# Sends of rows spread over the passes of a routed expert layer

**Profiler page.** How to read it: one execution, slowest core, us unless ns; L and a number is a source line. 1 busy time by engine, 2 the same in 40 slices (tenths; PEclk the granted TensorE clock), 3 DMA queues, 4 the chain that set the end, 5 groups by cost and what they waited for, 6 DMA issues and landing times.

```text
span 2326.3 us, 66168 instructions
## 1 busy us (share of the span) xinstructions
PE 2093.9 (90%) x27363; PEld 1733.5 (75%) x27363; DVE 1563.6 (67%) x3426; ACT 1268.0 (55%) x3517; POOL 981.1 (42%) x1119
## 2 busy tenths in 40 slices
PE   5899999999998999965999599999987799999997
PEld 4688888887875888844998366666665687888886
DVE  5877677767543666546774476665784587888886
ACT  4645554554324777622555376766754255666664
POOL 2443334333323444322787443420117767343333
PEclk9999999999999999966999799999998799999998
DMA  4101100111103000011452300000003376777674
GB/s 141 37 12 39 39 30 12 39 37 37 39 3 121 11 20 20 15 69 46 118 128 44 87 2 2 2 30 2 2 2 121 124 243 195 173 172 177 159 176 92
DMA packets 115724, 163.88 MB, mean 70 GB/s; under 512 B 31968, under 2 KB 92000, under 8 KB 114016
## 3 DMA queue, kind: packets, MB, share of 16 engines
q1 hardware_dynamic: 89024, 119.27, 16.5%
q0 software_dynamic: 26400, 40.39, 8.9%
HBM read 116.39 MB, written 43.23 MB: 69 GB/s over the span
## 4 chain that ended last, share of the span: by engine, by line
PE 63%; DVE 14%; issue 9%; POOL 8%; ACT 4%; DMA 3%; SPq 0%; POOLq 0%; DVEq 0%; ACTq 0%
PE bank L3110 9%; PE bank L1935 7%; PE bank L834 4%; PE bank L1522 4%; POOL blocks L501 3%; PE bank L924 3%; PE bank L934 3%; PE bank L938 3%; PE bank L1603 2%; DVE a_acc L1037 2%; PE bank L2342 2%; DVE f_Y L3273 2%; PE bank L1587 2%; PE bank L1570 1%; PE bank L2366 1%
## 5 line engine op out<-in xcount | busy, mean ns | idle before, releaser
L3353 POOL DMA_INDIRECT out<-f_Y,f_id x98 | 166.1, 1695 | 230.0 <-DVE f_Y L3273 147.0
L1037 DVE SCALAR_TENSOR_TENSOR a_acc<-a_praw,a_convw,a_acc 128x256 f32<-128x256 f32 x345 | 197.9, 580 | 10.2 <-ACT a_acc L1182 1.9
L3110 PE MATMUL bank<-f_exT,f_wp 128*128 128x512 f32 (+1 forms) x840 | 180.3, 362 | 4.2 <-DVE f_Hp L3254 2.7
L1120 DVE COPY_PREDICATED wa<-masks,bank 128x512 f32<-128x512 uint8 x128 | 93.4, 733 | 102.2 <-PE bank L938 102.1
L3110 PEld LDWEIGHTS bank<-f_exT,f_wp 128*128 128x128 f32 x840 | 138.9, 188 | 27.6 <-DVE f_Hp L3254 4.0
L501 POOL DMA_INDIRECT blocks<-wa,wd x128 | 131.9, 1030 | 39.7 <-issue 39.4
L834 PE MATMUL bank<-XT,wa 128*128 128x256 f32 x512 | 146.4, 415 | 0.0
L304 POOL TENSOR_SCALAR rs<-mv 128x2 f32<-128x2 f32 x42 | 10.6, 253 | 284.6 <-DVE mv L285 284.0
L1748 POOL TENSOR_TENSOR b_P<-b_P,b_rec 128x616 f32<-128x616 f32 x64 | 77.7, 1215 | 117.0 <-DVE b_rec L1657 117.0
L3273 DVE SCALAR_TENSOR_TENSOR f_Y<-bank,f_wsel,f_Y 128x256 f32<-128x256 f32 x294 | 122.5, 474 | 0.4 <-PE bank L3110 0.3
L1258 ACT ACTIVATE wa<-bank 128x256 f32<-128x256 f32 x160 | 59.4, 386 | 106.8 <-PE bank L924 105.8
(11 more groups left out here) (474 smaller groups left out, 6222.1 us busy)
## 6 DMA issues: line engine op xcount, KB each, us to landing
wa<-in_f_w SPq DMA_DIRECT2D x118, 384.0 KB, 4.0
wa<-in_c_w SPq DMA_DIRECT2D x64, 256.0 KB, 3.6
f_ex<-blocks SPq DMA_DIRECT2D x20, 584.0 KB, 5.2
wb<-grown SPq DMA_DIRECT2D x4, 1536.0 KB, 7.5
a_KQg<-grown SPq DMA_DIRECT2D x4, 1536.0 KB, 7.4
a_E<-decays SPq DMA_DIRECT2D x16, 256.0 KB, 4.0
f_ex<-blocks SPq DMA_DIRECT2D x9, 292.0 KB, 3.9
X<-in_x SPq DMA_DIRECT2D x4, 512.0 KB, 5.3
```

The costliest lines, as they stand in the source:

```text
L1037: i = v.e.scalar_tensor_tensor(A_, praw[:, c, :, j:j + BT_], convw[:, c, j:j + 1], A_, ALU.mult, ALU.add)
L1120: i = v.e.copy_predicated(xx[c % 2], masks[:, l].unsqueeze(2).broadcast_to([P, 2, H, R]), b.ap.rearrange("p (w h r) -> p w h r", w=2, h=H))
L3110: i = t.e.matmul(out_, lhsT[x], rhs[y], start=n == 0 and first, stop=n == 2 and last_, skip_group_check=True)
L3353: g.e.indirect_dma_start(out_rows, bass.IndirectOffsetOnAxis(ido[t % 4][:, m:m + 1], 0), Y[t % 2][:, m, :], None, bounds_check=B * T - 1, ...
```

**Old kernel.**

- time of the kernel before, median of 3: 2339.89 us
- profiled execution: its time, its span: 2328.12 us, 2326.3 us
- TensorE (PE) busy: 2093.9 us, 90%
- VectorE (DVE) busy: 1563.6 us, 67%
- ScalarE (ACT) busy: 1268.0 us, 55%
- GpSimd (POOL) busy: 981.1 us, 42%
- sends, line L501, 128 of them: 131.9 us busy, mean 1030 ns
- scatters, line L3353, 98 of them: 166.1 us busy, mean 1695 ns
- TensorE busy in 2000 to 2300 us: 296 of 300 us

**Task.**

```python
topk_idx, topk_w = _gate(x, gate_w, gate_bias)          # 8 of 32 experts, from 2 of 4 groups
g = jnp.einsum('th,eih->eti', x, expert_gate)
u = jnp.einsum('th,eih->eti', x, expert_up)
outs = jnp.einsum('eti,ehi->eth', jax.nn.silu(g) * u, expert_down)
outs_t = jnp.transpose(outs, (1, 0, 2))
gathered = jnp.take_along_axis(outs_t, topk_idx[:, :, None], axis=1)
final = (gathered * topk_w[:, :, None]).sum(1)
shared = _mlp(residuals, shared_gate, shared_up, shared_down)
return final.reshape(orig_shape) + shared               # x is 2048 x 256, I = 128
```

**Patch.** The 28 sends of the first half that are left for the last stage no longer stand at its start: ten go out two a pass in passes 0 to 4. At pass 5 only the late sends of blocks 0 and 1 follow (16 instead of 32). The other 66 go out three a pass in passes 6 to 27, by block, where before the late sends of blocks 4 to 7 stood eight at a time behind the fourth scatter of tiles 0 to 3. Ahead of each group GpSimd waits for the product of gate and up of the pass before (`hidden`).

```diff
+        EARLY, MORE = 2, 3
         SENT_AHEAD = 4 * (2 * NT + 3 - 26)
...
             late_sends = [("send", n, b) for b in range(NB4) for n in range(NTH, NT)]
-            order = [("stat", "F", last)] + sends[SENT_AHEAD:] + [("norm", "F", last)]
+            order = [("stat", "F", last), ("norm", "F", last)]
+            early, left = sends[SENT_AHEAD:SENT_AHEAD + EARLY * 5], sends[SENT_AHEAD + EARLY * 5:]
+            left = [s for b in range(2, NB4) for s in left + late_sends if s[2] == b]
+            turns_to_send = {p: early[p * EARLY:(p + 1) * EARLY] for p in range(5)}
+            for p in range(6, NP):
+                n = 3 if p < 14 else MORE
+                turns_to_send[p], left = left[:n], left[n:]
             for p in range(NP + LAG + 6):
                 order += at_pass.get(p, [])
                 if p == 5:
-                    order += [s for s in late_sends if s[2] < 4]
+                    order += [s for s in late_sends if s[2] < 2]
+                if turns_to_send.get(p):
+                    order += [("pass", p - 1)] * (p > 0) + turns_to_send[p]
...
                 if 0 <= t < NTILE and j < slots[t] // P:
                     order += [("scatter", t, j)]
-                    if j == 3:
-                        order += [s for s in late_sends if s[2] == t + 4]
...
                     elif what == "send":
                         send(g, s)
+                    elif what == "pass":
+                        g.wait_ge(hidden.sem, hidden.at[s[1],])
```

**Forecast.** It took GpSimd's in-order queue to bound the last stage, its scatters holding up TensorE through the Y copies: 18 us lost less 4 us of rows waits, +14 us, hence 2352 us, range 2342 to 2361.

**Effect.** The kernel now needs 0.6% more time.

The kernel after takes 2351.97 us (median of 16 runs, 2345.34 to 2359.23) against 2337.58 us (16 runs, 2325.08 to 2345.64) for the kernel before. The ratio is 1.006, with a 95% interval of 1.0045 to 1.0076: slower by 10.5 to 17.8 us.

A forecast was written before the change was run, and what follows sets the result against it.

The forecast's parts named there:

- 28 more sends: GpSimd's queue, last stage: 18 early sends and 10 of blocks 6 and 7 come ahead of tile 2's last scatter.
- about 23 us later: Tile 2's last scatter on GpSimd, issued by 1936.95 before, would end about 23 us later, at 1960.
- held at the first down products of tile 4: TensorE waits there for a bank, free near 1967 but wanted about 1948.79; partly already at tiles 2 and 3.
- The way that it named to the other side: Banks and scatters' slack absorb the lag, only rows waits vanish: about 2334 us; faster by over 0.2% had 0.12.
- about 4 us of the waits: Turns of tiles 6 and 7 waited 2.14 and 1.94 us for rows; earlier sends remove about 4 us.
- little would be won back after 2000 us: Last stage after 2000 us: TensorE is 98% busy, so little of the loss is recovered.
- added 6 us: Landing of tile 2's last scatter: 6 us, from 4 to 8 us, taken with ScalarE's copy before the bank frees.
- 18 us after TensorE wanted it: Bank of tile 4's first down product frees near 1967: 18 us lost, partly already at tiles 2 and 3.
- the forecast had 36: GpSimd's queue: the 28 sends ahead of tile 2's last scatter, at 1.28 us each, take 36 us.
- not 10: GpSimd before the first scatter: of 13.30 us idle, about 10 us are filled by the moved sends.
- not 3: GpSimd's late sends would start some 3 us earlier than before.
- its own sum of 14 us: Whole kernel: 18 us lost at the down products less 4 us of rows waits gives +14 us.

**Why the kernel became slower, and the prediction right.**

**The main cause.** GpSimd runs sends and scatters in one queue, in program order. The change takes 18 sends out of a stretch in which GpSimd is otherwise idle (18.14 and 2.44 us of idle time stand there now), and puts three sends ahead of each of the scatters of tiles 0 to 2. The last scatter of tile 2 then ends 99.9 us behind the start of tile 0's first product, not 77.1 us. ScalarE's first copy into a Y buffer must wait until such scatters have landed, the banks of the down products wait for the copy, and TensorE stops three times, for 4.28, 3.97 and 4.24 us, 12.5 us together. With a third Y buffer, and all sends and scatters in their places, the three waits vanished, and the stretch from tile 0's first product to tile 7's second one fell from 128.7 to 118.4 us (117.3 before the change).

**What the prediction had right.** It forecast 2352 us, and 2351.97 us was measured.

- It said that 28 more sends would stand between the first late send and tile 2's last scatter, and that this scatter would end about 23 us later. The traces have 76 sends there and not 48, and 99.9 - 77.1 = 22.8 us.
- It said that TensorE would be held at the first down products of tile 4, and partly already at tiles 2 and 3, by the copies into Y. The waits are there, one at each of the three tiles. The way that it named to the other side, that banks and scatters absorb the lag, did not happen.
- It said that about 4 us of the waits of 2.14 and 1.94 us for the rows of tiles 6 and 7 could go. Both went.
- It said that little would be won back after 2000 us. Behind tile 7's second product both kernels take 349.2 us.

**What was off.** The largest error is in how long a scatter takes to land. The forecast added 6 us, out of times of 4 to 8 us that count from a scatter's start, to the end of tile 2's last scatter, and the copy, and so had the bank of tile 4's first down product come free 18 us after TensorE wanted it. The scatter landed 4.04 us after its start, which is 2.5 us after its end, and TensorE went on 1976.81 - 1873.42 = 103.4 us behind tile 0's first product, where before the change it was at this place after 89.8 us: 13.6 us late and not 18. Against this, the forecast had no term for the slower clock behind a stop. The half product that was held up took 1.65 us and the product behind it 4.53 us instead of 2.96, so TensorE was 15.8 us late ahead of the turn of tile 6. The two waits for rows that had gone, 4.1 us, and small differences bring this to the 11.4 us of the whole stretch, where the forecast had 14.

The 23 us for the scatter came out with three errors that cancel. From the first late send to the end of that scatter GpSimd took 125.7 us and not 100.9, and its 13.30 us of idle time had shrunk to 0.30, so the 28 sends took 37.8 us, where the forecast had 36; of the idle time 13.0 us were filled and not 10; and the late sends started 1.9 us earlier and not 3. The last of these varies between executions: against the kernel before with a third Y buffer, whose sends stand in the same order, it is 3.3 us.

Counted by waits, the stretch lost 12.5 us in the three stops, 4.7 us in the three slower products behind them and 0.7 us in the half product, 17.9 us together. It gained 6.5 us: the waits for rows before were 7.7 us in all, with 1.61, 1.16 and 0.84 us at tiles 1, 2 and 5 that the forecast had left out, and after the change 0.6 us of them are left and TensorE waits 0.6 us for VectorE at the turn of tile 2.

The medians differ by 14.4 us, with an interval of 10.5 to 17.8 us that holds both 11.4 and 14. That the forecast met the median to a tenth of a microsecond is luck: its own sum of 14 us on the 2339.89 us then known for the kernel before gives 2354 us, it took 2352 without a term for the difference, and the median of 16 runs of the kernel before is 2337.58 us.

**Which part costs.** With the 28 early sends back at the start and only the late ones three a pass, the stretch took 125.9 us, 8.6 us more than before the change. With the late sends placed as before and only the early ones spread, it took 124.4 us, 7.1 us more. Both parts together cost 11.4 us and not 15.7 us. This is one lag of one queue, and TensorE pays it where it meets it: at the copies into Y in the one case (3.22 and 3.91 us), mainly at the rows of tile 4 in the other (10.86 us, after 1.38 us at a copy).

**What did not cost.** With the waits for passes taken out of GpSimd's queue the stretch took 129.0 us, with three stops at copies into Y as in the kernel after and a fourth of 0.49 us: the waits pace nothing in the part of the queue that matters, as GpSimd reaches them late. With a third Y buffer in the kernel before, the stretch took 117.6 us: the wait for Y was no limit there. The profiled execution of the kernel after was 13.6 us later at tile 0's first product, and that is no cost of the change either: the last stage had begun 15.0 us later, ahead of every send that was moved. What made the stages ahead of it slower in that execution stays open. Each stretch is read from one execution, so differences of a microsecond between these kernels should not be read as effects.

**What to carry to other kernels.**

An in-order queue has a budget for each stretch. Before spreading work over it, add up what it already has to do there: three sends of 1.28 us and a scatter of 1.85 us are 5.7 us, in a pass of 4.2 to 4.9 us. Work that can run while the queue is idle should stay there, however early it is; moved behind a deadline, it delays everything that shares the queue, here the scatters that free a buffer. And when a wait is removed by a further buffer, look for the next consumer of the same lag: here 12.5 us of waits for a buffer became 5.99 us of wait for rows. When adding up such a chain, count the landing of a DMA once: a time taken from the start of the instruction already holds the instruction's own 1.55 us.

**What the runs showed of the hardware.**

A stop of about 4 us can cost more than the 4 us. The windows view of the kernel after, around the first stop, has for each stretch its length, the busy time of each engine, and then the granted TensorE clock, the DMA share and GB/s:

```profile
1925.00:1929.00 4.00, 0.26 (x3) 0.06 (x1) 0.00 (x0) 0.35 (x1) 3.08 (x4) 1.00 0.63 148
1929.00:1935.00 6.00, 5.45 (x21) 4.45 (x22) 4.18 (x8) 4.86 (x10) 5.09 (x4) 0.72 0.50 108
1935.00:1948.00 13.00, 13.00 (x79) 11.40 (x78) 10.39 (x20) 4.93 (x9) 10.22 (x10) 1.00 0.84 234
```

TensorE did next to nothing for 4 us, and the mean granted clock behind it was 0.72, a mix of the levels of 1.2 and 2.4 GHz, before it was full again; the product in it took 4.51 us for 2.96. The Trainium skill, "TensorE: Matmul & The Clock Gate", Part 1: The HAM clock gate, says that the default state is throttled and that activity releases the throttle. The trace agrees, with 0.72 behind the stop and 1.00 in the busy 13 us that follow.

Not every such stop was followed by a slower product. With the waits for passes taken out, TensorE stopped for 3.16 us and the product behind took its usual 2.96 us; with the early sends back at the start it stopped for 3.22 us and the product took 4.51 us. And the price does not grow with the stop: behind the 5.99 us of the kernel after with a third Y buffer, the turn took 1.11 us for 0.66 and the down product 2.90 us for 1.67, at a granted clock of 0.50, which is 1.7 us together.

The last scatter of tile 0 in the kernel after was started at 1924.46 us, was done on GpSimd at 1926.02 and had landed at 1928.58, 2.6 us later; so a buffer is held for some time after GpSimd is done with it. The Trainium skill, "DMA: Bandwidth & Descriptors", Anatomy of one DMA — SWDGE (gpsimd) path, puts the fixed part of such a transfer at about 2.0 us, most of it the confirmation that the last byte has landed in the target memory; for 128 rows of 1 KB its fit gives an estimate of 2.3 us. The trace's 2.6 us from the end of the instruction is near it. From the start of the instruction it is 4.12 us, and that is what this kernel has to reckon with.
